# z and its sign in instructions of 1024 columns in place of 512

**Profile.** How to read it: one execution, slowest core, us unless ns; L and a number is a source line. 1 busy time by engine, 2 the same in 40 slices (tenths; PEclk the granted TensorE clock), 3 DMA queues, 4 the chain that set the end, 5 groups by cost and what they waited for, 6 DMA issues and landing times.

```text
span 1689.3 us, 31430 instructions
## 1 busy us (share of the span) xinstructions
PE 1424.0 (84%) x9038; PEld 803.5 (48%) x9100; DVE 1368.1 (81%) x1836; ACT 1058.5 (63%) x1564; POOL 1001.2 (59%) x840
## 2 busy tenths in 40 slices
PE   6889999999999999999999979869888887898940
PEld 3555555555655555556555545533333333333310
DVE  5778777877787778777877898769999999876767
ACT  5877777777777777777777766634444444443337
POOL 5555565556555655565556565418888888555520
PEclk9999999999999999999999999979999999999985
DMA  6889888888898888988888899968989887788889
GB/s 196 160 188 187 193 180 186 186 195 177 186 186 196 177 186 186 198 175 186 186 196 177 188 223 184 200 159 295 307 306 309 303 295 258 259 282 273 276 304 368
DMA packets 660741, 374.71 MB, mean 222 GB/s; under 512 B 606305, under 2 KB 607201, under 8 KB 660449
## 3 DMA queue, kind: packets, MB, share of 16 engines
q1 hardware_dynamic: 660704, 374.28, 86.4%
HBM read 131.01 MB, written 92.21 MB: 132 GB/s over the span
## 4 chain that ended last, share of the span: by engine, by line
DVE 28%; issue 25%; POOL 21%; PE 11%; DMA 6%; ACT 5%; DVEq 1%; POOLq 1%; ACTq 1%; SPq 0%
POOL shift L462 10%; DVE negmax L701 8%; DVE v L287 7%; POOL tp L457 6%; PE psum L1023 5%; DMA v<-v_scratch 4%; DVE p L705 3%; POOL x L470 3%; DVE zb L826 3%; POOL y L476 2%; DVE y L715 2%; ACT p L567 2%; DVE stats_y L711 2%; PE psum L880 2%; PE psum L882 1%
## 5 line engine op out<-in xcount | busy, mean ns | idle before, releaser
L567 ACT ACTIVATE p<-psum,shift 128x1024 f32<-128x1024 f32 x256 | 285.2, 1114 | 270.5 <-POOL shift L462 270.5
L462 POOL TENSOR_SCALAR shift<-negmax 128x1 f32<-128x1 f32 x256 | 240.6, 940 | 289.3 <-DVE negmax L701 276.3
L954 PE MATMUL psum<-tp 128*128 128x512 f16 x1536 | 375.4, 381 | 16.2 <-POOL tp L457 16.1
L1023 PE MATMUL psum<-v,wu 128*128 128x512 fp8e4 x1536 | 340.1, 379 | 22.2 <-DMA v<-v_scratch 16.5
L705 DVE SCALAR_TENSOR_TENSOR p<-p,rden 128x1024 bf16<-128x1024 f32 x256 | 339.8, 1327 | 15.4 <-ACT p L543 12.1
L880 PE MATMUL psum<-pT,g 128*128 128x256 f16 x1024 | 281.2, 275 | 71.3 <-issue 48.5
L701 DVE TENSOR_REDUCE negmax<-psum 128x1 f32<-128x1024 f32 x256 | 311.9, 1218 | 8.5 <-PE psum L954 7.6
L543 ACT ACTIVATE p<-p,rden 128x1024 f16<-128x1024 f32 x256 | 293.7, 1147 | 21.5 <-DVE rden L684 21.5
L881 PE MATMUL psum<-pT,g 128*128 128x256 bf16 x1024 | 280.6, 274 | 0.0
L882 PE MATMUL psum<-pT,g 128*128 128x256 f16 x1024 | 280.6, 274 | 0.0
L1023 PEld LDWEIGHTS psum<-v,wu 128*128 128x128 fp8e4 x1536 | 148.4, 98 | 209.0 <-issue 31.0
(11 more groups left out here) (111 smaller groups left out, 2363.3 us busy)
## 6 DMA issues: line engine op xcount, KB each, us to landing
xb<-x SPq DMA_DIRECT2D x32, 1024.0 KB, 6.3
out<-zb SPq DMA_DIRECT2D x64, 512.0 KB, 5.0
x<-x SPq DMA_DIRECT2D x31, 1024.0 KB, 6.1
xb<-z_scratch SPq DMA_DIRECT2D x41, 512.0 KB, 6.8
y_scratch<-y SPq DMA_DIRECT2D x32, 512.0 KB, 3.3
yb<-y_scratch SPq DMA_DIRECT2D x32, 512.0 KB, 8.2
z_scratch<-zb SPq DMA_DIRECT2D x16, 1024.0 KB, 8.3
v_scratch<-v SPq DMA_DIRECT2D x30, 544.0 KB, 8.3
```

The lines of the kernel that those rows point to most:

```text
L462: eng.tensor_scalar(shift[:, t % 2:t % 2 + 1], negmax[:, t % 2:t % 2 + 1], SCORE_F, None, ALU.mult).then_inc(shift_ready, 1)
L567: eng.activation(p32[:, t % 2], S[t % 2].rearrange("p a n -> p (a n)"), ACT.Exp, bias=shift[:, t % 2:t % 2 + 1], scale=SCORE_F, accum_out= ...
L954: last = eng.matmul(S[t % 2][:, h], tp16[:, par, 0, stat, rows], tp16[:, par, 1, mov, h * HALF:(h + 1) * HALF], start=(stat == 0 and mov = ...
L1023: last = eng.matmul(banks[a], wu[:, c, dy, a, half * P:(half + 1) * P], v[:, a, c, dy:dy + H].rearrange("p h w -> p (h w)"), start=(c == 0 ...
```

**Starting point.**

| what | before |
|---|---|
| time, median of 3 runs | 1688.16 us (1686.34 to 1691.36) |
| profiled execution's span | 1689.3 us |
| VectorE (DVE) busy in the span | 1368.1 us (81%) |
| VectorE busy in 1200 to 1300 us, second stage | 98.58 us of 100 |
| TensorE (PE) busy in 1200 to 1300 us | 83.26 us of 100 |
| GpSimd (POOL) busy in 1200 to 1300 us | 86.09 us of 100 |
| ScalarE (ACT) busy in 1200 to 1300 us | 44.50 us of 100 |
| granted TensorE clock, 1200 to 1300 us | 1.00 |

**Reference program.**

```python
y = softmax(theta_x @ phi_x) @ g_x            # per image
wy = conv1x1(y, Ww, bw)
z = batchnorm(wy) * gamma + beta + x          # statistics over all images
a = sign(z)                                   # forward value of _binary_act
bw = mean(|w|) * sign(w)                      # forward value of _binarize_weights
out = batchnorm(conv3x3(a, bw)) * gamma1 + beta1 + z
```

**Patch.** z and its sign are each formed per half of the channels, over all 1024 pixels, in two instructions per image; the semaphores `wyb_done`, `z_ready` and `sign_ready` count two per image in place of four. `wy` of a half of the channels is signalled once, after both its banks, and waits for the z of that half to be whole.

```diff
@@ -592,14 +592,13 @@
                 if in_batch(b - 2):
                     copy_m(0, b - 2, [psum[:, 4 + a] for a in range(PLANES)])
                 if in_batch(b):
-                    for i in range(4):
-                        o, h = i // 2, i % 2
-                        if i == 0:
+                    for o in range(KT):
+                        if o == 0:
                             wait_count(eng, v_dve, 2 * (b - 1))
                             wait_count(eng, v_pool, 2 * (b - 1))
-                        wait_alone(eng, z_ready, 4 * b + i + 1)
-                        eng.activation(img[:, par, o, 1 + h * RH:1 + (h + 1) * RH, 1:1 + W],
-                                       zb[:, par, o, h * HALF:(h + 1) * HALF].rearrange("p (r w) -> p r w", w=W),
+                        wait_alone(eng, z_ready, 2 * b + o + 1)
+                        eng.activation(img[:, par, o, 1:1 + H, 1:1 + W],
+                                       zb[:, par, o].rearrange("p (r w) -> p r w", w=W),
                                        ACT.Sign, bias=c0[:, o:o + 1], saturate=False).then_inc(sign_ready, 1)
                     if par == 0:
                         eng.activation(zc[:, n], zb[:, par, 1], ACT.Copy).then_inc(z_kept, 1)
...
@@ -809,21 +808,20 @@
                     wait_count(eng, conv_done[0], PLANES * (b - 2))
                     if isinstance(b, int) and b <= 2:
                         eng.wait_ge(border_ready, 3)
-                    wait_alone(eng, sign_ready, 4 * b)
+                    wait_alone(eng, sign_ready, 2 * b)
                     for plane in DVE_PLANES:
                         transform(eng, plane, 1 - par).then_inc(v_dve, 1)
                 if in_batch(b):
-                    for i in range(4):
-                        o, h = i // 2, i % 2
-                        eng.wait_ge(wyb_done, 4 * b + i + 1)
-                        if i == 0:
+                    for o in range(KT):
+                        eng.wait_ge(wyb_done, 2 * b + o + 1)
+                        if o == 0:
                             eng.wait_ge(xb_loaded[par], 16 * (n + 1))
                             wait_count(eng, z_stored[par], 16 * n)
-                            wait_count(eng, sign_ready, 4 * (b - 1))
+                            wait_count(eng, sign_ready, 2 * (b - 1))
                             if par == 0:
                                 wait_count(eng, z_kept, n)
-                        cols = slice(h * HALF, (h + 1) * HALF)
-                        eng.scalar_tensor_tensor(zb[:, par, o, cols], psum[:, i], a0[:, o:o + 1], xb[:, par, o, cols],
+                        eng.scalar_tensor_tensor(zb[:, par, o], psum[:, 2 * o:2 * o + 2].rearrange("p a n -> p (a n)"),
+                                                 a0[:, o:o + 1], xb[:, par, o],
                                                  op0=ALU.mult, op1=ALU.add).then_inc(z_ready, 1)
                 if in_batch(b - 2):
                     results(0, b - 2, b - 2, [psum[:, 4 + a] for a in range(PLANES)])
...
@@ -930,11 +928,12 @@
             def wy_again(b, par, n):
 
                 eng.wait_ge(yb_loaded[par], 16 * (n + 1))
-                for i in range(4):
-                    o, h = i // 2, i % 2
-                    wait_count(eng, z_ready, 4 * (b - 1) + i + 1)
-                    three(psum[:, i], lambda a: ww16[:, a, o * P:(o + 1) * P],
-                          lambda a: yb[:, par, a, h * HALF:(h + 1) * HALF], True, True).then_inc(wyb_done, 1)
+                for o in range(KT):
+                    wait_count(eng, z_ready, 2 * (b - 1) + o + 1)
+                    for h in range(NH):
+                        last = three(psum[:, 2 * o + h], lambda a: ww16[:, a, o * P:(o + 1) * P],
+                                     lambda a: yb[:, par, a, h * HALF:(h + 1) * HALF], True, True)
+                    last.then_inc(wyb_done, 1)
 
             def turn(b, par, _):
                 for t in range(NT):
```

More of the change, by code:

```diff
@@ L374, in turn_b1 @@
                 if in_batch(b + 2, 2, B - 1):
-                    wait_alone(eng, wyb_done, 4 * (b + 1))
+                    wait_alone(eng, wyb_done, 2 * (b + 1))
                     load_y(b + 2, par)
                 if in_batch(b):
-                    wait_alone(eng, z_ready, 4 * (b + 1))
+                    wait_alone(eng, z_ready, 2 * (b + 1))
                     if in_batch(b + 2, 2, B - 1):
@@ L394, in _ @@
                 eng.wait_ge(v_stored[i], 16 * (B // 2 - 1))
-            eng.wait_ge(z_ready, 4 * B)
+            eng.wait_ge(z_ready, 2 * B)
             def load_z(b, r, half):
```

**Estimate beforehand.** The prediction took the second stage's chain from first z through last sign to GpSimd's and VectorE's transforms as the bound. A delay of 0.25 us per image, times 32, gave 8 us and 1696 us, 8 times in 10 within 1691 to 1700.

**After the run.** Run time stayed within half a per cent, up by 0.26%.

| what | before | after |
|---|---|---|
| time, median of 13 runs each | 1688.79 us (1686.34 to 1691.45) | 1692.6 us (1689.73 to 1695.85) |
| ratio to before | | 1.0026, 95% interval 1.0014 to 1.0037 |
| span of the profiled execution | 1689.3 us | 1693.7 us (its own time 1695.85 us) |
| VectorE busy in the whole span | 1368.1 us | 1372.4 us |

The change made the kernel slower by a quarter of a percent. VectorE executes 64 instructions fewer (1772 in place of 1836) and is busy 4.3 us longer, which is the first hint that its busy time isn't all work.

A forecast was written before the change was run, and what follows sets the result against it.

The forecast's parts named there:

- VectorE's own work doesn't set the turn: Second stage: VectorE's savings before its transforms only lengthen its wait; otherwise 0.25 us saved per image brings 1680 us (faster: 0.11).
- the engines take turns at the images: Second stage's transforms on 8-bit images: VectorE's end is set by GpSimd's start, about 1.05 us after GpSimd's two transforms end.
- two wide signs end later than four narrow ones: Second stage, first z to last sign: about 3.8 us in place of 3.56, 0.25 us later per image.
- all 32 images pay it: Second stage's 32 turns: the last sign's delay of 0.25 us per image, times 32, costs 8 us.
- TensorE's later projection `wy` of the next image costs nothing: Second stage: TensorE's second projection starts some 0.4 us later, but TensorE has idle time each turn.

**Why the prediction was right, and by how much it was off.**

**The cause.** The kernel became slower because the last sign of an image ends later: 3.73 us after the image's first z began, where it ended after 3.56 us. The whole turn hangs on that moment. The sign releases GpSimd's two transforms, VectorE's last transform ends about 5.8 us after they begin, and only then can the next z start. A turn held by its signs went from 9.46 to 9.64 us. That is 0.18 us for each of 32 images, and yet the whole kernel lost only 3.8 us, because 13 turns of the kernel before had been held by something else, a store, and by more than that on average (9.72 us).

**That VectorE's own work doesn't set the turn: right.** It was argued from two places of the trace before, where VectorE's transforms took 5.78 or 4.22 us and both times ended 5.81 us after GpSimd's began (1.08 us after GpSimd's ended; the prediction said about 1.05). With 0.54 us of statistics per turn taken from VectorE, some 17 us in all, the kernel before took 1688.88 us, ratio 0.9997 (0.9983 to 1.0011). The change itself took 0.25 us per image from VectorE and made the turn longer.

**That the engines take turns at the images: right, as far as the times show.** GpSimd's transforms took 1.89 and 2.88 us, VectorE's 1.39 and 2.91 us in the kernel before. With VectorE starting at 0.02, 1.16 and 1.59 us after GpSimd, its two ended after 5.80, 5.81 and 5.81 us. Each of its transforms ended a little over 1 us after the GpSimd transform that it found running: it waits for it to end, and then runs, ahead of GpSimd's next one. Both inputs of each transform are parts of `img`, which lies in SBUF. The Trainium skill has a rule for this case in "SBUF — State Buffer", section "Who interferes with whom": a VectorE instruction with two inputs in SBUF contends with a GpSimd instruction that reads SBUF; and by its section "SBUF: two separate sides" whichever starts first holds the shared ports for its whole instruction. The trace agrees, with these numbers; no run looked at the ports themselves.

**That two wide signs end later than four narrow ones: right in its direction, too large.** The prediction put the delay at 0.25 us per image, from wide instructions elsewhere in the kernel. Two z's ended at 2.46 us as estimated (2.5), and the sign took 1.15 us, the lower end of the estimate, so that the last sign came 0.17 us later and the turn grew by 0.18. Undoing either half showed the mechanism: with z alone put back into narrow instructions the last sign ended after 3.98 us and the kernel took 1698.63 us; with the sign alone put back, 3.96 us and 1700.22 us. Narrow signs can follow narrow z's closely, so that behind the last z only a short sign is left; wide ones pay a whole wide sign there, but begin it 0.25 us earlier because wide z's are done sooner.

**That all 32 images pay it: wrong, and this is the step that failed.** The forecast was 8 us, 0.25 us times 32; measured were 3.8 us, ratio 1.0026 (1.0014 to 1.0037). The measured time lies in the stated range because the range was wide enough for half the effect, not because the sum was right. In the kernel before, 13 of 31 turns were held not by the signs but by an older store of `v`, for whose buffer GpSimd waited; they took 9.72 us on average, more than the 9.64 us of the changed kernel's turn. Those turns lost nothing, they even gained. With the store issued earlier the kernel before had even turns of 9.46 us and took 1685.67 us, ratio 0.9978 (0.9968 to 0.9988), so the store is shown as their cause. The sum over the stage: 28 turns of 0.18 us are 5.0 us; the changed kernel's first three turns cost 1.8 us against that even kernel, part of it one wait of 2.3 us for a store; less 3.3 us that the stores cost before and no longer cost: 3.5 us, where the intervals of the two traces differ by 3.4.

Why the changed kernel is spared this wait stands in the two traces. In the kernel before every second store of `v` follows a 1 MB store of z and took 8.6 to 9.0 us to land, the others 7.5 to 7.7 (from 1179 us on). One of the slow ones, and GpSimd's transforms that waited for it:

```profile
1294.64 0.37 SPq L388 DMA_DIRECT2D v_scratch<-v  x1
...
1303.77 4.73 POOL L287 TENSOR_TENSOR v<-img 128x1024 fp8e4<-128x1024 fp8e4 x2 [1.55 <-DMA v_scratch<-v]
```

It landed 8.8 us after its issue, at 1303.4 us, and the transforms began 0.3 us later; the last sign had ended at 1303.34 us and would have released them at about 1303.5. In the changed kernel:

```profile
1261.28 0.37 SPq L388 DMA_DIRECT2D v_scratch<-v  x1
...
1270.83 4.72 POOL L287 TENSOR_TENSOR v<-img 128x1024 fp8e4<-128x1024 fp8e4 x2 [1.48 <-ACT img L600]
```

The slow stores took as long there (8.5 to 9.0 us from 1184 us on; this one 8.9, to 1270.2 us), but they had 9.55 us until the transforms that need the buffer, in place of some 8.9 us until the sign's release before. SyncE issues the store when the z's of a turn are done, 0.25 us sooner, and the signs of the next image end later, because the turn is 0.18 us longer and the last sign 0.17 us later in it. So the sign, which ended at 1270.65 us, came last. No run changed this lead alone.

**That TensorE's later projection `wy` of the next image costs nothing: borne out.** It began 1.33 us after the first z (1258.61 and 1257.28) where it had begun after 0.79 us (1253.00 and 1252.21); the prediction had put this at some 0.4 us. TensorE still sat idle 1.70 us in the turn until a z released it, and no z waited for it: VectorE's idle time ahead of its z's is 0.0 us in 1150 to 1400 us.

**What to carry to other kernels.**

A busy engine is not always a working one: where the same instruction has two lengths in one trace, see whether its end, and not its length, keeps a fixed distance to another engine, and count what it saves ahead of such a wait as nothing. Merging instructions of a chain from engine to engine saves their fixed parts (0.25 us for z here), but the last piece of the second engine grows to a full wide one; compare when the last piece ends. Here widening one of the two engines alone cost the most, 3.96 to 3.98 us to the last sign in place of 3.56 with both narrow and 3.73 with both wide. Before a cost per turn is multiplied by the number of turns, look at several turns in a row: here every second one was held by something else, a store whose wait hid part of what the change costs.

**What the runs showed of the hardware.**

The time for which one engine is held up by the other at these images stands in the profile inside the instruction's length, as busy time and not as a wait: VectorE's transform was 1.39 us or 2.9 us long at the same size, and taking 17 us of other work from VectorE left it with longer transforms and hardly any idle time (0.22 us in the turn shown). A VectorE instruction with one operand in PSUM and one in SBUF showed nothing of the kind: four narrow z's took 2.71 us beside GpSimd's work and 2.73 us at the stage's first image, where GpSimd sat idle. GpSimd's addition of 512 columns took 2.24 us where it met VectorE's transform (1.26 us at its shortest), and its subtraction of the same size 1.27 us beside z.

The same 544 KB store took 8.6 to 9.0 us to land where a 1 MB store of z was issued just ahead of it, 7.5 to 7.7 us behind one of 512 KB, and 3.0 to 5.9 us where it was issued ahead of that turn's loads of x and store of z.
